# Degree products per pair of blocks, one turn for twelve tiles, column sums placed earlier, joint builds in twenty units

## What was changed

Four parts:

1. In units 0 to 19 the two chunks of a block are built in one bank (one accumulation, one copy by ScalarE, one add by VectorE) where each chunk had its own.
2. In the late units more column sums of A are placed between the blocks, the third group of 25 among them; by the counts in the code, 69 of 75 lie there and 6 are left to the end, where it was 47 and 28.
3. In hop 1 the edges of a pair of blocks are counted by two products of 128 columns, where it was four of 64.
4. The degrees of the twelve dense tiles go through one transfer into twelve rows of `tmp` and one product with a 12 x 12 unit matrix, after unit 6 of hop 1; it was eight products there and eight after unit 10. After unit 10, four tiles are left.

```diff
+JOINT_UNITS = 20
-DEGREES = {6: (0, 8), 10: (8, 16), 11: (16, 19), 12: (19, 21), 13: (21, 22)}
+DEGREES = {6: (0, 12), 10: (12, 16), 11: (16, 19), 12: (19, 21), 13: (21, 22)}
+DENSE_TILES = ND // P
...
+        deg_rows = tmp[0:DENSE_TILES, 0:P]
+        unit_rows = tmp[0:DENSE_TILES, P:P + DENSE_TILES]
...
+        def share_degs(f, b):
+            return share_bank(f, b // 2)[0:1, 2 * HALVES * W:2 * HALVES * W + 2 * W]
...
+        def joint_bank(b):
+            return psA[b % 2][:, b // 2 * GC:b // 2 * GC + MN]
+        def builds_of(u, b):
+            return [(b * BC, joint_bank(b))] if u < JOINT_UNITS else list(zip(range(b * BC, b * BC + BC), build_banks(b)))
...
+                if f == 1:
+                    sp.wait_ge(s_ind, 1)
+                    sp.wait_ge(s["degs"], UB)
+                    sp.dma_start(deg_rows, ring[0:1, 0:ND].rearrange("o (t d) -> o t d", d=P)).then_inc(s_turned, 16)
...
-                for c, bank in enumerate(build_banks(b)):
-                    act.wait_ge(s_bld, built_at(u, b * BC + c))
-                    nc.scalar.copy(share_a[:, b * BC + c, :], bank).then_inc(s_evac, 1)
+                for k, bank in builds_of(u, b):
+                    act.wait_ge(s_bld, built_at(u, k))
+                    nc.scalar.copy(share_a[:, k, :], bank).then_inc(s_evac, 1)
...
+            joint = JOINT_UNITS * UC // four
+            v("stt", built[0:joint], block_range[0:joint], float(W // WA), built[0:joint], ALU.mult, ALU.max)
+            v("cp", blocks(chunk_min)[0:joint], block_min[0:joint].unsqueeze(2).to_broadcast([joint, BC, BC]))
...
-                    if 0 < u <= BUILD_UNITS:
+                    if 0 < u <= BUILD_UNITS and (u > JOINT_UNITS or k % BC == 0):
                         add_build(u - 1, k, ast)
...
+                if f == 1:
+                    dve.wait_ge(s_diag, 1)
+                    v("ts", unit_rows, diag_rows, 0.0, None, ALU.is_equal)
                 open_adds(s)
+                if f == 1:
+                    dve.wait_ge(s_turned, 16)
...
+                            first = not joint or k == slots[0]
+                            last = mm(joint_bank(b) if joint else build_banks(b)[k - slots[0]], hot_r[p][:, k, :],
+                                      hot_m[:, k, :], start=first, stop=not joint or k == slots[-1])
...
-                        to = min(summed + (0 if tiles > 2 else 2 + b // 2 if tiles == 2 else 4), (GD - 1) * NT)
+                        to = min(summed + (2 if tiles > 2 else 3 + b // 2 if tiles == 2 else 4), GD * NT)
...
-                    if f == 1:
-                        for k in slots:
-                            mm(share_deg(f, b), ones_h[:, 0:1], hot_1[:, k, :],
-                               start=k == slots[0], stop=k == slots[-1])
+                    if f == 1 and b % 2 == 0:
+                        pair = hot_1[:, b * BC:(b + 2) * BC, :].rearrange("p (b c) w -> p b c w", c=BC)
+                        for c in range(BC):
+                            mm(share_degs(f, b), ones_h[:, 0:1], pair[:, :, c, :], start=c == 0, stop=c == BC - 1)
...
                     lo, hi = SCALED[g]
+                    if hi == DENSE_TILES:
+                        pe.wait_ge(s_turned, 16)
+                        mm(turned(lo, hi), deg_rows, unit_rows, start=True, stop=True).then_inc(s_turn, 1)
+                        return
```

More of the change, by code:

```diff
@@ L67 @@
 BUILD_UNITS = FIRST + 1
-assert SETS < BUILD_UNITS < COUNT_UNITS
+JOINT_UNITS = 20
+assert SETS < JOINT_UNITS < BUILD_UNITS < COUNT_UNITS
 A_CLEARS = ((0, 5), (5, 10), (10, 17), (17, NT))
@@ L77 @@
 REST_1 = 22
-DEGREES = {6: (0, 8), 10: (8, 16), 11: (16, 19), 12: (19, 21), 13: (21, 22)}
+DEGREES = {6: (0, 12), 10: (12, 16), 11: (16, 19), 12: (19, 21), 13: (21, 22)}
+DENSE_TILES = ND // P
+assert DEGREES[6] == (0, DENSE_TILES)
 SCALED = [*DEGREES.values(), (REST_1, NT)]
@@ L169, in gnn_program @@
         thr = sb("thr", [P, 2], F32)
+        diag_rows = sb("diag_rows", [P, ND // P], F32)[0:ND // P, :]
         iotm = sb("iotm", [P, MN], F16)
@@ L289, in share_deg @@
             return share_bank(f, b // 2)[0:1, at:at + W]
+        def share_degs(f, b):
+            return share_bank(f, b // 2)[0:1, 2 * HALVES * W:2 * HALVES * W + 2 * W]
+        s_turned = sem("s_turned")
+        s_diag = sem("s_diag")
         s_in = sem("s_in")
@@ L407, in built_at @@
         def built_at(u, k):
-            return u * UC + k + 1
+            return u * UB + k // BC + 1 if u < JOINT_UNITS else JOINT_UNITS * UB + (u - JOINT_UNITS) * UC + k + 1
         def adda_at(u, k):
-            return len(A_CLEARS) + u * UC + k + 1
+            return len(A_CLEARS) + built_at(u, k)
+        def joint_bank(b):
+            return psA[b % 2][:, b // 2 * GC:b // 2 * GC + MN]
+        def builds_of(u, b):
+            return [(b * BC, joint_bank(b))] if u < JOINT_UNITS else list(zip(range(b * BC, b * BC + BC), build_banks(b)))
         def width_of(u):
@@ L550, in round_unit @@
                                                 ).then_inc(ROUND["landed"][k], 16)
+            pool.iota(diag_rows, [[1, DENSE_TILES]], base=0, channel_multiplier=-1,
+                      allow_small_or_imprecise_dtypes=True).then_inc(s_diag, 1)
             pool.wait_ge(s_src, 16)
@@ L1339, in first_unit @@
                     if u < BUILD_UNITS:
[L1340 to L1345, removed]
+                        joint = u < JOINT_UNITS
+                        if u == 0:
+                            pe.wait_ge(s_stat, 4)
+                        elif joint:
+                            pe.wait_ge(s_evac, built_at(u - 1, b * BC))
+                        elif b < 2 and u == JOINT_UNITS:
+                            pe.wait_ge(s_evac, built_at(u - 1, (b + 2) * BC))
+                        for k in slots:
+                            if not joint and (b >= 2 or u > JOINT_UNITS):
+                                pe.wait_ge(s_evac, built_at(u, k - 2 * BC) if b >= 2 else built_at(u - 1, k + 2 * BC))
+                            first = not joint or k == slots[0]
+                            last = mm(joint_bank(b) if joint else build_banks(b)[k - slots[0]], hot_r[p][:, k, :],
+                                      hot_m[:, k, :], start=first, stop=not joint or k == slots[-1])
+                            if not joint or k == slots[-1]:
+                                last.then_inc(s_bld, 1)
                     pe.wait_ge(S[0]["landed"][p][b], landed_at(u, b))
@@ L1405, in column_sums @@
                     g, t = divmod(n, NT)
+                    if n == (GD - 1) * NT:
+                        pe.wait_ge(s_path, 1)
                     last = mm(col_sum(g), ones_h[:, 0:1], A[:, t, g * GC:(g + 1) * GC],
```

## What the kernel has to compute

```python
def layer0(h, w, W, b):                  # 3125 nodes x 256, 50000 edges, sorted by dst
    msg = (h @ W)[src] * w[:, None]
    return relu(segment_sum(msg, dst, 3125) + b)

def layer1(x, W, b):                     # three hops
    out_norm = clip(segment_sum(ones, src, 3125), 1) ** -0.5
    in_norm  = clip(segment_sum(ones, dst, 3125), 1) ** -0.5
    h = x
    for i in range(3):
        h = segment_sum((h * out_norm[:, None])[src], dst, 3125) * in_norm[:, None]
        h = h @ W[i] + b[i]
        if i < 2: h = relu(h)
    return h

x = layernorm(x + layer0(x, edge_weight, W0, b0))
x = layernorm(x + layer1(x, W1, b1))
```

## Where the time went without the edit

| what | before |
|---|---|
| median of three runs (lowest to highest) | 1036.2 us (1035.26 to 1037.71) |
| the profiled execution's own time | 1038.49 us |
| its span in the profile | 1036.7 us |
| busy PE, DVE, ACT, POOL | 933.9, 650.7, 260.3, 750.9 us |
| share of the chain that ended last: PE, POOL, issue, DVE, DMA | 36%, 30%, 13%, 10%, 9% |
| granted TensorE clock, mean over the span | 0.968 of full speed |
| first stage | to about 532 us |
| hop 1, hop 2, hop 3 | about 532 to 710, 710 to 870, 870 to 1036 us |

### Profiler output for the unedited kernel

The page is one execution under the profiler, slowest core; times in us unless marked ns, Lnnn a source line. Parts: engine busy times, 40 slices in busy tenths (PEclk is TensorE's granted clock), DMA queues, the critical chain, the costliest instruction groups (busy, mean ns, idle before and its releaser), DMA issues.

```text
span 1036.7 us, 19202 instructions
## 1 busy us (share of the span) xinstructions
PE 933.9 (90%) x6337; PEld 651.9 (63%) x6396; DVE 650.7 (63%) x2625; ACT 260.3 (25%) x596; POOL 750.9 (72%) x775
## 2 busy tenths in 40 slices
PE   4699999999999988888899999989999979999985
PEld 3598887777777777666544455655445655445654
DVE  8899999898888883688752223483122374122487
ACT  8433333333333320234320001251000253000011
POOL 7777777777777777777727777674777776777773
PEclk9999999999999999988899999899999998999997
DMA  4333333333333333567645555573555676555685
GB/s 153 98 97 99 96 102 99 102 101 102 102 99 102 106 103 103 154 182 217 195 168 159 155 156 158 165 216 116 159 159 155 180 236 217 160 158 160 194 237 177
DMA packets 68648, 152.86 MB, mean 147 GB/s; under 512 B 14884, under 2 KB 38670, under 8 KB 68544
## 3 DMA queue, kind: packets, MB, share of 16 engines
q0 software_dynamic: 41616, 121.49, 41.3%
q1 hardware_dynamic: 26928, 30.09, 8.6%
HBM read 130.29 MB, written 21.22 MB: 146 GB/s over the span
## 4 chain that ended last, share of the span: by engine, by line
PE 36%; POOL 30%; issue 13%; DVE 10%; DMA 9%; DVEq 1%; ACT 0%; POOLq 0%
POOL rows L537 23%; PE psA L1489 10%; PE psW L1489 8%; DMA rows<-hp_d,src 7%; POOL rows L570 7%; PE psA L1391 5%; PE psH L1463 3%; PE psG L1463 2%; PE psW L1319 2%; PE psG L1319 2%; DMA rows<-x_in,src 2%; DVE W L938 1%; DVE A L922 1%; DVE hp L966 1%; DVE hp L963 1%
## 5 line engine op out<-in xcount | busy, mean ns | idle before, releaser
L537 POOL DMA_INDIRECT rows<-x_in,src x391 | 392.9, 1005 | 121.3 <-issue 115.2
L570 POOL DMA_INDIRECT rows<-hp_d,src x357 | 344.5, 965 | 141.8 <-issue 97.8
L1489 PE MATMUL psA<-A,hp 128*128 128x512 bf16 x863 | 203.0, 379 | 2.1 <-issue 0.2
L1319 PEld LDWEIGHTS psG<-W,rows 128*128 128x128 f32 x784 | 168.7, 308 | 53.0 <-DMA rows<-x_in,src 28.5
L1319 PEld LDWEIGHTS psW<-W,rows 128*128 128x128 f32 x780 | 167.1, 307 | 53.7 <-DMA rows<-x_in,src 29.5
L1319 PE MATMUL psG<-W,rows 128*128 128x32 f32 (+1 forms) x784 | 167.5, 376 | 18.4 <-DMA rows<-x_in,src 10.8
L1319 PE MATMUL psW<-W,rows 128*128 128x32 f32 (+1 forms) x780 | 165.5, 374 | 18.0 <-issue 8.1
L614 ACT CAST hp<-psA 128x400 bf16<-128x400 f32 x280 | 124.1, 495 | 229.0 <-PE psA L1345 139.8
L1489 PEld LDWEIGHTS psA<-A,hp 128*128 128x128 bf16 x900 | 82.2, 98 | 86.5 <-issue 0.4
L1391 PE MATMUL psA<-W,acc 128*128 128x256 f32 x396 | 124.8, 448 | 8.0 <-DVE acc L1264 2.1
L1231 DVE TENSOR_TENSOR acc<-acc,psG 128x128 f32 x90 | 26.0, 289 | 153.1 <-PE psG L1463 146.2
(11 more groups left out here) (164 smaller groups left out, 861.9 us busy)
## 6 DMA issues: line engine op xcount, KB each, us to landing
hp_d<-hp SPq DMA_DIRECT2D x75, 192.0 KB, 2.9
rows<-x_in,src POOLq DMA_INDIRECT x391, 2.8
rows<-hp_d,src POOLq DMA_INDIRECT x357
x_d<-ring SPq DMA_DIRECT2D x25, 128.0 KB, 2.5
ring<-x_d SPq DMA_DIRECT2D x25, 128.0 KB, 3.6
ring<-x_in SPq DMA_DIRECT2D x24, 128.0 KB, 3.4
out<-ring SPq DMA_DIRECT2D x24, 128.0 KB, 3.7
W<-w_in SPq DMA_DIRECT2D x1, 768.0 KB, 4.8
```

Of the source, the lines that this page charges most:

```text
L537: pool.indirect_dma_start(row_slot(p, k), None, x, bass.IndirectOffsetOnAxis(ap=src[:, u * UC + k:u * UC + k + 1], axis=0)).then_inc(S[0][ ...
L570: pool.indirect_dma_start(rows[:, row_of(n, k), :], None, hp_d[(f - 1) % 2], bass.IndirectOffsetOnAxis(ap=column, axis=0)).then_inc(r["lan ...
L1319: last = mm(share(0, b)[:, h, 0:width], row_slot(p, k)[:, h * P:(h + 1) * P], hot_w[p][:, k, 0:width], start=k == slots[0], stop=k == slot ...
L1489: last = mm(psD(g, h), hp[:, t, part, h * P:(h + 1) * P], A[:, t, g * GC:(g + 1) * GC], start=t == 0 and part == 0, stop=t == NT - 1 and p ...
```

## Timing with the edit

Run time went down by 0.78%.

| what | before | after |
|---|---|---|
| median of six runs (lowest to highest) | 1035.73 us (1033.11 to 1037.71) | 1027.08 us (1025.65 to 1027.95) |
| ratio, 95% interval | | 0.9922 (0.99 to 0.9943) |
| profiled execution, its span | 1038.49, 1036.7 us | 1026.85, 1025.0 us |
| last gather of the first stage begins | 516.15 us | 513.50 us |
| first gather of hop 1 | 534.91 us | 530.78 us |

The kernel is faster by 8.1 us (5.9 to 10.4) by the ratio. The two traces are 11.7 us apart, because the profiled execution of before took 1038.49 us where its median is 1035.73. Of these 11.7 us, 4.1 us lie ahead of hop 1's first gather and 8.3 us between the first gathers of hop 1 and hop 2 (177.7 us, then 169.4 us). Hops 2 and 3 together are 0.8 us longer.

What follows compares the result with a forecast made beforehand. It took GpSimd's gathers to bound the first stage and TensorE, with the gathers as second floor, hop 1. 2 us from joint builds plus 5.5 us in hop 1 made 7.5 us less: 1028.7 us, between 1025.0 and 1033.0.

Steps and rivals of the forecast that it cites:

- TensorE ended last in hop 1: Between the stages and in hop 1 TensorE ends last; GpSimd's back-to-back gathers are a second floor in hop 1.
- waited 7.9 us in all for TensorE: Hop 1: GpSimd's gathers, otherwise back to back, waited 7.9 us in all for TensorE.
- Half the count products go; I count 1 us: Hop 1, TensorE: half of the count products go, counted as 1 us.
- The turn, 2.6 us: Hop 1, TensorE: twelve turns become one; 16 took 3.76 us, so 11 fewer give 2.6 us.
- The column sums, 4.8 us: 22 column sums leave the end for late units where GpSimd sets the pace; 0.216 us each, 4.8 us.
- TensorE gains 8.4 us in all and 5.5 of the 7.9 us come through: Hop 1: TensorE gains 8.4 us; a wait for the first rows meets the first saved time, leaving 5.5 us.
- The joint builds, 2 us through shorter gathers: First stage, 160 gathers of twenty units: shorter gathers give 6.9 us at most; a quarter to a third counted, 2 us.
- nothing moves the first gather of hop 1: Start of hop 1: gathers start when the stored rows have landed, which nothing in the change moves.
- nothing is given back in hops 2 and 3: Hops 2 and 3: nothing of the 7.5 us saved is given back there.
- The way to be slower: Late units' moved sums meet half-clock TensorE; VectorE's wait for turned degrees delays hop 1: about 1039 us; slower 0.05.

## Looking back

### Why the prediction was right in the time and wrong in some of its terms

The main cause of the gain is TensorE work taken out of hop 1: TensorE had fallen behind GpSimd's gathers there, and now the gathers set the pace. From the first to the last of hop 1's 119 gathers it took 157.3 us before and takes 150.4 us after. GpSimd's idle time between these gathers fell from 41.4 to 35.9 us, and 35.9 us is what 118 of the 0.30 us steps take that lie between two gathers when nothing is waited for (110 of them took 33.5 us before). So all 5.5 us of waiting for TensorE are gone; the other 1.4 us are shorter gathers, and why they are shorter is open. With everything but the joint builds the idle time was 35.9 us too, and the kernel 7.0 us faster (ratio 0.9932, 0.9914 to 0.9949). With the joint builds alone it was 41.4 us, as before. What the 8.1 us hold beyond the 5.5 us is not shown piece by piece; the joint builds' shorter gathers in the first stage (2.9 us less busy) are a part of it at most.

The forecast was 1028.7 us, between 1025.0 and 1033.0; measured were 1027.08 us. Point by point:

- That TensorE ended last in hop 1 and that the gathers' pace is the floor behind it: right.
- That the gathers "waited 7.9 us in all for TensorE": a misreading. The eight pieces of the 7.9 us each hold the 0.30 us step that lies between any two gathers, 2.4 us together, so only 5.5 us were to be had. From the first gather of hop 1 to the first of hop 2 the gain was 8.3 us, which looks like the 7.9 us and is not: 5.5 us are the waits, 1.4 us the shorter gathers, and 1.4 us lie behind the last gather, where the kernel with the joint builds alone, which changes nothing there, is 1.2 us shorter as well.
- "Half the count products go; I count 1 us": wrong, the worst step. The count products per pair alone shortened the time from the first to the last gather by 5.0 us, and the kernel by 6.1 us (3.8 to 8.4). The trace of before had the price ready: 0.15 us on the chain for the two products of a block, 60 times, 9 us; and 0.46 us for the row products behind them, where hop 2, which counts nothing, has many blocks of 0.35 us. One pair fell from 1.22 to 1.01 us, which for 30 pairs is 6.3 us. The term was set without a row.
- The turn, 2.6 us: right in size. Alone it shortened the time from the first to the last gather by 2.7 us and the kernel by 2.3 us (ratio 0.9978, 0.9959 to 0.9996).
- The column sums, 4.8 us: about right as work, since 25 sums of 5.40 us at the end became six of 1.46 us. Alone they shortened the time from the first to the last gather by 2.3 us, and TensorE then waited 1.68 us for the first gathered rows.
- That TensorE gains 8.4 us in all and 5.5 of the 7.9 us come through, because the first saved time meets a wait for the first rows: the 5.5 us came out, by luck. All of the waiting went, not a part of it; the wait for the first rows came too (2.01 us) and kept none of it back. The column sums, the turn and the counts alone shorten the time from the first to the last gather by 2.3, 2.7 and 5.0 us, 10.0 us together, and together with the joint builds by 6.9 us: the floor was reached with room to spare. Counts and turn without the column sums already leave 36.0 us of idle time.
- The joint builds, 2 us through shorter gathers: near in size, but not in the window read for it. All 391 gathers of the first stage were busy for 388.7 and 389.3 us in the two kernels with joint builds and for 390.5 to 393.7 us in the six without, 2.9 us less in the mean. The 160 from the 25th on (units 3 to 22), with the steps between them, took 211.3 and 211.7 us against 212.8 to 213.3 us, 1.6 us less in the mean. But units 3 to 12 gained 3.0 to 4.1 us on before and units 13 to 20 lost 1.8 to 2.7 us of it: the window read for the forecast, 120 to 230 us, even has a longer mean after (1037 against 1009 ns). Why the later units' gathers grew is open. Whole kernels put the part at 3.6 us (1.6 to 5.7) alone and about 1 us on top of the rest (0.9922 against 0.9932), which the intervals can't tell from nothing.
- That nothing moves the first gather of hop 1: it came 4.1 us earlier in the trace after. Over all eight traces it lies between 529.8 and 536.3 us, and what share of the 4.1 us the change has is open.
- That nothing is given back in hops 2 and 3: borne out as far as the traces tell. They are 0.8 us longer together, and the eight traces differ by up to 4.0 us there.
- The way to be slower, column sums that throw TensorE behind at half clock in the late units and a wait of VectorE for the turned degrees, did not happen: with these sums alone the ratio was 0.9940, and with the turn alone 0.9978.

So the time came out although two steps were wrong. The counts were 4 us too small, but only 5.5 us of waiting were to be had, and even the forecast's smaller sum of TensorE work exceeded that; and the 5.5 us were the right size for a wrong reason.

Two rules of the Trainium skill bear on this. "TensorE: Matmul & The Clock Gate", section "Architectural detail: the array is 16× 32×32, not 1× 128×128", says that TensorE can pull weight loads ahead of products still in flight. The trace agrees: the loads of a second block without count products began at 558.63 us under dense products that ran to 559.01 us. "SBUF — State Buffer", section "Who interferes with whom", says that a VectorE instruction in a two-port mode and a GpSimd instruction lock each other out, and that a tensor-tensor add has no such mode but, with both inputs in SBUF, contends with GpSimd's reads. Gathers are indeed longer beside VectorE's first-stage work (1009 ns, and 966 ns behind the builds), and taking 80 adds away shortened the first stage's 391 gathers by 2.9 us in all; no run here tells which of VectorE's instructions lengthens them.

### What to carry to other kernels

Read the price of a small product from the chain, where its effect on its neighbours is counted, and not from its share of the products: here two 64-column products with a one-column weight cost 0.15 us a block, and the twelve products behind them took 0.46 us instead of 0.35 us. A wait that the profile names holds the engine's ordinary step too: of 7.9 us in eight pieces 2.4 us were that step, and 0.9 us in three pieces were no waiting at all. Where two engines run close together, write down both floors first: parts that took 2.3, 2.7 and 5.0 us off hop 1 alone (10.0 us in all) took off 6.9 us together with the joint builds, and the counts and the turn by themselves took off 5.9 us. A single window's mean is a poor witness for a stage: beside the joint builds the gathers were shorter up to about 147 us and longer from there to about 230 us.

### What the runs showed of the hardware

- The time from the last gather of the first stage to the first of hop 1 goes with TensorE's granted clock between 515 and 535 us: 16.8 to 17.7 us in the four kernels where it was 1.00 of full speed (2.4 GHz), and 18.8 to 20.5 us in the four where its mean was 0.86 to 0.93. Three of the first four have more column sums between the late blocks; but the fourth, with the joint builds alone, has not, so the sums are not shown to be the cause. Nor is the clock shown to be the cause of the shorter time.
- One float32 product of 12 rows with a 12 x 12 matrix (and a transfer ahead of it) replaced twelve products of one column: it kept TensorE busy for 0.4 us, where 16 of the others took 3.76 us on the chain, 0.235 us each.
